# Edge convolution: each step's sum added straight into its node tiles, in two half-height operations

### What is the reference?

```python
def _L1_gnn_ref(x, edge_attr, edge_index, W_edge, b_edge, W_node, b_node, ...):
    e = edge_attr @ W_edge.T + b_edge          # 50000 x 256
    h = x @ W_node.T + b_node                  # 3125 x 256
    row, col = (edge_index[0], edge_index[1])
    msg = e * h[row]
    agg = jax.ops.segment_sum(msg, col, num_segments=x.shape[0])
    ...
```

### What was edited?

`keep` adds the two halves of a step's sum to the two node tiles that they belong to, in two operations of 64 partitions and 256 elements each. The tile numbers are worked out in registers of VectorE. The semaphore `kept` counts two for each step. The clearing of the odd slots and the call of `merge_windows` in this stage are gone; the attention stage still has both.

```diff
             def _(dve):
                 dve.sem_inc(messaged, UN)
-                dve.sem_inc(kept, UN)
+                dve.sem_inc(kept, 2 * UN)
                 dve.sem_inc(ready, 2)
-                nc.vector.memset(m.sums[:, NT:SLOTS], 0.0).then_inc(cleared, 1)
-                dve.wait_ge(cleared, 1)
                 dve.wait_ge(numbered, 3)
...
                 def keep(r, u):
                     t, i = step_at(dve, m, r * UN + u)
+                    odd = dve.snap((t * 41) >> 10)
+                    low = dve.snap(dve.bass.s_assert_within(t - odd * NT, 0, NT - 1, skip_runtime_bounds_check_because="41 / 1024 tells the odd slots"))
+                    high = dve.snap(dve.bass.s_assert_within(low + odd, 0, NT - 1, skip_runtime_bounds_check_because="odd slots end at the last tile"))
                     dve.wait_ge(multiplied, r * UN + (u + 1 + UN))
-                    dve.wait_ge(kept, r * UN + (u + UN))
-                    at = m.sums[:, bass.ds(t, 1), 0:F]
-                    nc.vector.tensor_tensor(at, at, acc(u).unsqueeze(1), ALU.add).then_inc(kept, 1)
+                    dve.wait_ge(kept, r * (2 * UN) + 2 * (u + UN))
+                    for part, tile in ((slice(0, P // 2), high), (slice(P // 2, P), low)):
+                        at = m.sums[part, bass.ds(tile, 1), 0:F]
+                        nc.vector.tensor_tensor(at, at, acc(u)[part].unsqueeze(1), ALU.add).then_inc(kept, 1)
...
-                dve.wait_ge(kept, last * UN + 2 * UN)
-                merge_windows(nc, m, F)
...
                 def add_up(r, u):
                     pe.wait_ge(ready, r * UN + (u + 3))
-                    pe.wait_ge(kept, r * UN + (u + 1))
+                    pe.wait_ge(kept, r * (2 * UN) + 2 * (u + 1))
```

More of the change, by code:

```diff
@@ L1693, in edge_convolution @@
             st.sem(x) for x in ("w", "index", "made", "ready", "multiplied", "kept", "seeded"))
-        cleared = st.sem("cleared")
         messaged, rounded, opened = st.sem("messaged"), st.sem("rounded"), st.sem("opened")
```

### What did one profiled run look like?

How to read it: one execution, slowest core, us unless ns; L and a number is a source line. 1 busy time by engine, 2 the same in 40 slices (tenths; PEclk the granted TensorE clock), 3 DMA queues, 4 the chain that set the end, 5 groups by cost and what they waited for, 6 DMA issues and landing times. The chain is left out here.

```text
span 3151.5 us, 54706 instructions
## 1 busy us (share of the span) xinstructions
PE 2657.6 (84%) x12020; PEld 2080.1 (66%) x12021; DVE 1989.4 (63%) x3891; ACT 1355.5 (43%) x2868; POOL 1074.7 (34%) x1184
## 2 busy tenths in 40 slices
PE   4677788737994899999997999999959996869798
PEld 3545555424552677777775888888848874647587
DVE  5386677877888444435214666666689986965411
ACT  1013332207882333333332444444459966855222
POOL 1276677742112000000003666666600006820043
PEclk9898899968997899999998999999979998989899
DMA  3698899956775000000004777777711114033253
GB/s 103 223 303 282 273 309 309 313 144 197 219 219 177 1 1 9 1 9 9 1 9 160 213 214 215 215 212 214 215 29 42 38 47 152 1 137 118 75 179 130
DMA packets 246940, 450.34 MB, mean 143 GB/s; under 512 B 29767, under 2 KB 142351, under 8 KB 245418
## 3 DMA queue, kind: packets, MB, share of 16 engines
q1 hardware_dynamic: 189868, 268.45, 27.2%
q0 software_dynamic: 56960, 180.47, 18.3%
HBM read 353.83 MB, written 95.96 MB: 143 GB/s over the span
## 5 line engine op out<-in xcount | busy, mean ns | idle before, releaser
L1826 PE MATMUL bank<-conv_w,conv_eT 128*128 128x256 f32 x2352 | 541.2, 380 | 4.2 <-DMA conv_eT<-in_edges 4.2
L1826 PEld LDWEIGHTS bank<-conv_w,conv_eT 128*128 128x128 f32 x2352 | 434.1, 190 | 56.2 <-DMA conv_eT<-in_edges 5.0
L1758 POOL DMA_INDIRECT conv_h<-table_h,conv_ix x392 | 389.0, 992 | 211.9 <-issue 113.1
L613 POOL DMA_INDIRECT x<-table_qv,scores_ix x300 | 283.8, 946 | 235.0 <-ACT scores_ix L519 157.0
L1523 ACT ACTIVATE area<-bank,nodes_bi,nodes_sc 128x320 f32<-128x320 f32 x320 | 197.5, 617 | 378.6 <-PE bank L1440 378.6
L1671 DVE SCALAR_TENSOR_TENSOR x<-bank,nodes_w,x 128x256 f32<-128x256 f32 x200 | 96.6, 484 | 324.4 <-PE bank L1449 324.3
L1782 DVE TENSOR_TENSOR conv_msg<-bank,conv_h 128x512 f32<-128x512 f32 x196 | 135.5, 692 | 193.8 <-PE bank L1826 193.8
L1290 PE MATMUL bank<-attend_pv,x 128*128 128x260 f32 x800 | 221.1, 404 | 30.4 <-POOL attend_pv L1221 26.4
L633 PE MATMUL bank<-sums,area 128*128 x800 | 233.0, 420 | 11.3 <-issue 6.3
L519 ACT ACTIVATE scores_ix<-src 128x2 int32 x200 | 40.5, 203 | 408.1 <-DVE area L814 327.7
L1290 PEld LDWEIGHTS bank<-attend_pv,x 128*128 128x128 f32 x800 | 137.2, 191 | 114.1 <-issue 66.2
(11 more groups left out here) (473 smaller groups left out, 5775.8 us busy)
## 6 DMA issues: line engine op xcount, KB each, us to landing
conv_eT<-in_edges SPq DMA_DIRECT2D x196, 384.0 KB
x<-edge_v SPq DMA_DIRECT2D x200, 256.0 KB, 3.0
edge_v<-x SPq DMA_DIRECT2D x150, 256.0 KB, 4.6
hidden_rows<-top_wide SPq DMA_DIRECT2D x25, 512.0 KB, 3.5
projected<-spline_hst SPq DMA_DIRECT2D x10, 960.0 KB, 4.4
ball_hT<-projected SPq DMA_DIRECT2D x5, 1920.0 KB, 19.1
top_wd<-in_top_wd SPq DMA_DIRECT2D x8, 1024.0 KB
table_qv<-sums SPq DMA_DIRECT2D x50, 128.0 KB, 1.7
```

The costliest lines, as they stand in the source:

```text
L613: nc.gpsimd.indirect_dma_start(out=qv(u)[:, g - u * G, :], out_offset=None, in_=m.d_qv, in_offset=bass.IndirectOffsetOnAxis(ap=ix[:, g:g + ...
L1758: nc.gpsimd.indirect_dma_start(out=h[:, u, g, :], out_offset=None, in_=m.d_h, in_offset=bass.IndirectOffsetOnAxis(ap=ix[:, u * G + g:u * G ...
L1826: mm = nc.tensor.matmul(banks[u][:, g * F:(g + 1) * F], eT[:, u, g, c], w[:, c], start=False, stop=c == EC - 1, skip_group_check=True)
```

### How fast was the old version?

| | before |
|---|---|
| median time | 3153.89 us (3152.86 to 3155.55) |
| profiled execution, its time | 3153.17 us |
| profiled execution, its span | 3151.5 us |
| busy: TensorE matmul, VectorE, ScalarE, GpSimd | 2657.6, 1989.4, 1355.5, 1074.7 us |
| mean granted TensorE clock | 0.933 |

### What was predicted before the run?

TensorE was taken to set the edge convolution's pace, 3.06 us a step. The starting time less the fold plus one last keep, 3153.89 - 13.12 + 0.41, gave 3141.2 us, between 3138.5 and 3148.

### What happened to the run time?

The edit hardly moved the run time (-0.41%).

| | before | after |
|---|---|---|
| median time | 3152.86 us (9 runs, 3145.80 to 3158.61) | 3138.22 us (9 runs, 3134.71 to 3147.66) |
| profiled execution, its time | 3153.17 us | 3137.53 us |
| profiled execution, its span | 3151.5 us | 3135.8 us |
| VectorE busy, instructions | 1989.4 us, 3891 | 2059.7 us, 4084 |
| mean granted TensorE clock | 0.933 | 0.934 |

The ratio of the times is 0.9959, 95% interval 0.9946 to 0.9972: the kernel became faster by 8.8 to 17.0 us (0.0028 and 0.0054 of 3152.86).

The account below looks back on a forecast made before the run.

Parts of the forecast that it names:

- The fold is the gain: End of the edge convolution: the fold, 13.12 us, stands alone after the last keep and all of it counts.
- The clearing was worth nothing: Stage start: the 5.26 us clearing ends 11 us before the first message, which waits for TensorE; removing it gains nothing.
- The second operation costs the steps nothing: Each step: a second keep of 0.41 us fits VectorE's 0.99 us idle before the message, so TensorE doesn't wait.
- What was left: Idle before the message, per step: 0.2 to 0.5 of the 0.99 us remains after register issue growth of 0.1 to 0.4.
- The danger I named: Steps: registers need far more than 0.6 us, VectorE paces at 3.2 us, adding 27 us, about 3169; slower: chance 0.09.
- only the last keep: End of the stage: of the added keeps only the last, which nothing hides, adds time, 0.41 us.

Follow-up runs that it names:

- a second set of runs: The changed kernel measured once more with no edit, against the kernel before: median 3135.32 us in 5 runs, ratio 0.9953 (0.9939 to 0.9966).

### Why was the prediction right?

I had forecast 3141.2 us, between 3138.5 and 3148: 12.7 us less than before, from a fold of 13.12 us that leaves the path and 0.41 us for a last keep. The median of 9 runs is 3138.22 us, a shade under the lower bound; the ratio 0.9959, taken of the 3153.89 us that I started from, gives 3141.0 us. The interval of the ratio is a gain of 8.8 to 17.0 us.

**The fold is the gain.** The claim was that the fold of the odd sums stands alone behind the last keep and that all of it counts. Between the last keep and the next stage's first VectorE operation there were 13.47 us and are 0.32 us. With the clearing and the fold put back, keep still in halves, the kernel took 3150.01 us, as much as the kernel before (ratio 1.0002, 0.9993 to 1.0011), and the 13.12 us stood at the same place. With keep whole and both left out, so that the odd windows' sums are missing from the output, it took 3136.09 us, as much as the changed kernel. The fold's leaving the path is the main cause of the measured outcome: 13.15 us at the end of the stage.

**The clearing was worth nothing,** as claimed. The first message waits for TensorE's projection, and that for the edges' transfer. With the clearing the stage took 23.06 and 23.81 us to its first sum, without it 23.35 to 24.11 us.

**The second operation costs the steps nothing,** as claimed, since VectorE had 0.99 us idle a step before the message while TensorE sets the pace. 193 steps took 591.22 us before and 591.23 us after, with keep whole or in halves. What was left, 0.2 to 0.5 us by my estimate, is 0.48 us before the message. The danger I named, register work of far more than 0.6 us a step, didn't come: issue time before the one-hot operation grew by 0.11 us a step. That it is this room which hides the operation, and no cheapness of fewer partitions, was shown by a keep in four operations: each took 416 ns like one of 128 partitions (414 ns), VectorE set the pace at 3.43 us a step, and the kernel took 3214.77 us.

**The step that was mis-sized is the cost where nothing hides it.** I put "only the last keep" at 0.41 us. The last steps, behind the last projection, took 4.04 us before and 5.51 us after, 1.47 us more, because three of the added operations lie on the path there and not one. TensorE there waits for VectorE's split of the message, and an earlier pair of keeps stands in front of that split. From the traces: the last split starts 1.49 us after the one before it in place of 0.93 us (+0.56); from there to the end of the middle keep it is 1.59 us in place of 1.18 (+0.41); and the last keep starts 0.05 us later after that one's end and is 0.45 us longer. Three operations at 0.41 us would be 1.23 us; most of the rest is lost overlap. In these steps a whole keep let the next operation start 0.33 us after its own start; a half on partitions 64 to 127 starts 0.44 us after the half on partitions 0 to 63, and the next operation again waits for its end. With both halves on partitions 0 to 63 (the upper 64 rows of every sum left out) a pair took 0.73 us in place of 0.86, and the last steps 5.13 us.

The Trainium skill, "VectorE: DVE Perf Modes", section "Two Vector instructions with no wait between them", gives as a model that an instruction is held until every earlier Vector instruction has finished when one of its inputs starts in another group of 32 partitions than the first input that was last read from that memory, or its output in another group than the last one written there. The traces agree: 0.43 to 0.45 us from start to start for halves or quarters at changing partitions, against 0.33 to 0.34 us for two halves with the same start.

**What the sum doesn't hold.** The stage is 11.4 us shorter in the profiled executions, by 13.15 for fold and block end, less 1.47 for the last steps and 0.29 for the start. The medians differ by 14.6 us. In a second set of runs they differ by 16.4 us, and the stage of its profiled execution is 10.7 us shorter. The other 3 to 6 us lie outside the stage, in stretches whose instructions are the same, and my sum has no term for them. That 12.7 us came out so near the middle of the interval is partly luck: the last steps cost 1.1 us more than I had put down, and this remainder made up for it.

In seven profiled executions of six kernels that differ only within this stage, the part ahead of it took 1683.3 to 1689.0 us, without any order by fold, clearing or keep. The part behind it took 827.0 to 833.2 us, without order by fold (829.32 us with the fold and halves, 831.87 us without it and with a whole keep), but with one by keep: 831.58 and 831.87 us with a whole keep, 827.04 to 829.57 us in the four executions with two operations, 833.24 us with four. The traces show where much of that lies, in stretches where TensorE was granted half its clock (1.2 GHz in place of 2.4) for longer, and they are other stretches in each kernel. In the kernel before the granted clock was 0.64 in the 30 us that begin 10 us behind the stage, against 0.73 to 0.79 in the other six executions. With keep whole and no fold, and with keep in four, it was 0.60 in the 17 us that begin 455 us behind the stage, against 0.82 to 0.90 in the other five, and there the same eight matmuls took 3.78 us that take 1.99 us in the changed kernel. Why the clock fell earlier or later isn't shown.

A gain of 11.4 us is a ratio of 0.9964, inside both intervals (0.9946 to 0.9972 and 0.9939 to 0.9966); one of 10.7 us lies at the edge of the second. I read the remainder as scatter; that no small systematic part hides in it isn't shown.

### What carries over to other kernels?

Work at the end of a stage that stands alone on one engine can be paid for inside the loop, as long as that engine has idle time in each step which ends on another engine: compare the idle time in front of the waiting operation (0.99 us here) with the start-to-start spacing of what is added (0.57 us where VectorE runs without a stop), not with its duration (0.42 us). An operation of 64 or 32 partitions took 416 ns here and one of 128 took 414 ns, so splitting it in two doubled the price: two halves fit, and four quarters cost 70 us in the steps. Count the steps behind the loop separately: there the same operations are on the path, and there were three of them, not one.

### What did the runs show of the hardware that I had not expected?

- Two VectorE additions at alternating starting partitions (0, then 64) don't overlap: 0.86 us for the pair, 0.89 us or more to the next operation. At the same starting partition it was 0.73 us for the pair, and at the least 0.66 to 0.70 us to the next.
- Issue time in front of an operation shrank when its engine got more work: 35.0 us before the one-hot operations with two half keeps, 11.6 us with four quarters, although the program then issues more.
- The edge convolution's 193 steps repeat to 0.01 us (591.22 or 591.23 us in six executions with TensorE setting the pace), while the stages around it, unchanged, vary by 5.7 us ahead of it and 6.2 us behind it. Behind it, much of this goes with stretches at a lower granted TensorE clock: 0.60 in place of 0.82 to 0.90 in one stretch of 17 us.
